# First two gelus ahead of the q/k norms' logarithm, and GpSimd sums the halves for the LayerNorm averages

**Profiler page.** How to read it: one execution, slowest core, us unless ns; L and a number is a source line. 1 busy time by engine, 2 the same in 40 slices (tenths; PEclk the granted TensorE clock), 3 DMA queues, 4 the chain that set the end, 5 groups by cost and what they waited for, 6 DMA issues and landing times.

```text
span 2440.2 us, 56170 instructions
## 1 busy us (share of the span) xinstructions
PE 2147.9 (88%) x22154; PEld 1400.6 (57%) x22154; DVE 1782.6 (73%) x5458; ACT 1042.4 (43%) x3122; POOL 623.6 (26%) x508
## 2 busy tenths in 40 slices
PE   6888888876999999588589999999999999999997
PEld 5777777764788888233245544454444544445443
DVE  5555555557778775789688888888877888878884
ACT  2333333331223232245345654555545555455552
POOL 0000000004223220552542333223332334422330
PEclk9999999999999999799689999999999999999999
DMA  3000000011332221441100000000000000000000
GB/s 146 12 12 12 10 12 12 13 44 42 83 114 83 86 82 31 123 126 44 70 14 14 1 9 13 13 13 1 1 5 1 19 14 18 14 10 18 14 18 18
DMA packets 64035, 84.35 MB, mean 35 GB/s; under 512 B 14564, under 2 KB 52024, under 8 KB 63784
## 3 DMA queue, kind: packets, MB, share of 16 engines
q1 hardware_dynamic: 57256, 63.65, 8.4%
q0 software_dynamic: 6528, 17.25, 2.4%
HBM read 59.38 MB, written 21.50 MB: 33 GB/s over the span
## 4 chain that ended last, share of the span: by engine, by line
PE 27%; DVE 18%; ACT 4%; issue 2%; POOL 0%; DMA 0%; SPq 0%; ACTq 0%; DVEq 0%; POOLq 0%
PE bank L1472 7%; PE bank L1488 4%; PE bank L1546 4%; PE bank L1445 3%; DVE qk_rows L1747 2%; DVE ss L1752 2%; PE bank L1522 2%; PE bank L1535 2%; DVE pr L1780 2%; PE bank L1501 2%; DVE pr L1793 1%; DVE pr L1792 1%; PE bank L1515 1%; PE bank L1513 1%; DVE pT L1798 1%
## 5 line engine op out<-in xcount | busy, mean ns | idle before, releaser
L1390 POOL TENSOR_TENSOR qk_rows<-qk_rows,rs 128x512 f32<-128x512 f32 x128 | 162.5, 1269 | 741.4 <-DVE rs L1751 741.4
L677 ACT ACTIVATE gelu<-p_h,b 128x360 f32<-128x360 f32 x192 | 107.6, 561 | 273.4 <-PE p_h L618 263.6
L1780 DVE CUSTOM_DVE_ANT_0 pr<-bank,mask 128x128 f32<-128x128 f32 (+1 forms) x512 | 158.5, 349 | 52.0 <-PE bank L1515 50.5
L1472 PE MATMUL bank<-xn_hi,w1f_hi 128*128 128x512 f16 (+1 forms) x352 | 136.8, 389 | 37.1 <-ACT on L1645 32.2
L241 ACT ACTIVATE t_f<-p_f 128x32 f32<-128x32 f32 x256 | 50.4, 197 | 268.0 <-PE p_f L169 268.0
L750 POOL DMA_INDIRECT rin<-h_rows,tok x72 | 108.5, 1507 | 205.7 <-PE p_t L604 168.2
L1445 PE MATMUL bank<-wqkv_hi,hs_hi 128*128 128x512 f16 x384 | 146.5, 382 | 13.1 <-DVE wqkv_lo L1281 13.1
L304 DVE SCALAR_TENSOR_TENSOR keep<-t_f,cell 128x32 f32<-128x32 f32 x256 | 49.4, 193 | 148.5 <-ACT t_f L241 148.5
L634 PE MATMUL p_y<-w_hi,hid_hi 128*120 128x256 f16 x576 | 157.1, 273 | 0.0
L634 PE MATMUL p_y<-w_hi,hid_lo 128*120 128x256 f16 x576 | 157.0, 273 | 0.0
L634 PE MATMUL p_y<-w_lo,hid_hi 128*120 128x256 f16 x576 | 157.0, 273 | 0.0
(11 more groups left out here) (306 smaller groups left out, 6804.7 us busy)
## 6 DMA issues: line engine op xcount, KB each, us to landing
w_raw<-in_L_ffn_W SPq DMA_DIRECT2D x16, 1024.0 KB, 9.2
expert_rows<-yout SPq DMA_DIRECT2D x24, 360.0 KB, 3.1
xt<-in_xT_tb SPq DMA_DIRECT2D x4, 1024.0 KB, 10.2
h_rows<-rows SPq DMA_DIRECT2D x32, 128.0 KB, 1.7
xr<-in_x_rows SPq DMA_DIRECT2D x8, 512.0 KB, 5.3
x_kept<-x SPq DMA_DIRECT2D x16, 256.0 KB, 3.2
x_chunk<-x_kept SPq DMA_DIRECT2D x16, 256.0 KB, 2.7
out_features<-x SPq DMA_DIRECT2D x16, 256.0 KB, 2.2
```

The costliest lines, as they stand in the source:

```text
L677: nc.scalar.activation(gelu[u % 3][:, :], p_h[u % 3][:, :], ACT.Gelu, bias=b1[c // CPE][:, j:j + 1], scale=1.0 / E_SCALE).then_inc(gelu_re ...
L1390: nc.gpsimd.tensor_tensor(t, t, rs[m % 2][:, :], ALU.add).then_inc(added, 1)
L1472: last = mm(out, w1[f // NP_][a][:, k, o:o + size], xn[b][:, k, :], start=(k == 0 and a + b == 0), stop=(k == KD - 1 and a == 1))
L1780: last = V.tensor_tensor_reduce(out=pr[g][b % 3][:, i:j], in0=bank[S_BANKS[g]][:, i:j], in1=mask[:, i:j], scale=-1.0, scalar=3e38, op0=ALU ...
```

**Old kernel.**

| | before |
|---|---|
| median of 3 runs | 2441.71 us (2441.01 to 2443.19) |
| the profiled execution's own time | 2442.18 us |
| its span in the profile | 2440.2 us |
| TensorE matmuls busy | 2147.9 us (88%) |
| VectorE busy | 1782.6 us (73%) |
| ScalarE busy | 1042.4 us (43%) |
| GpSimd busy | 623.6 us (26%) |
| granted TensorE clock, mean | 0.974 of full speed |

**Reference program.**

```python
def _layer(x, wqkv, qs, ksc, wo, lg, lb, w1, b1, w2, b2):
    h = shift_token(x)
    q, k, v = jnp.split(h @ wqkv, 3, axis=-1)
    q, k, v = (to_heads(q), to_heads(k), to_heads(v))   # 8 heads of 64
    q = l2norm(q) * qs
    k = l2norm(k) * ksc
    q, k = rotary_xpos(q, k)
    o = local_attention(q, k, v)                        # windows of 128
    x = x + o.transpose(0, 2, 1, 3).reshape(b, n, INNER) @ wo
    h = shift_token(x)
    mu = h.mean(-1, keepdims=True)
    var = h.var(-1, keepdims=True)
    h = (h - mu) / jnp.sqrt(var + 1e-05) * lg + lb
    a, g = jnp.split(h @ w1 + b1, 2, axis=-1)
    h = a * jax.nn.gelu(g, approximate=False)
    return x + h @ w2 + b2
```

**Patch.** In the turns with feed-forward, ScalarE loads the gelu set after the third value copy, does gelus 0 and 1, loads the logarithm and exponential set, does the norms' logarithm and exponential, and loads the gelu set again. The transposes of q and k on TensorE come as 2, 3 and 3 after chunks 3, 4 and 5 instead of 2 each after chunks 2 to 5, and ScalarE's copies of them follow the last gelus. GpSimd adds the two blocks of x into one, and later the two blocks of squares, and mean and variance are one product each.

```diff
+    x_sum = xn_raw[:, 0, :]
...
+        def add_halves(n, p):
+            pool.wait_ge(xmid_ready, 2 * n + 2)
+            nc.gpsimd.tensor_tensor(pair(x_sum), x_mid(0, p, 0), x_mid(1, p, 1), ALU.add).then_inc(halves_added, 1)
+
+        def add_squares(n):
+            pool.wait_ge(sqx_ready, n + 1)
+            nc.gpsimd.tensor_tensor(x_sum, x_sum, sqx[:, 1, :], ALU.add).then_inc(halves_added, 1)
+
         def body(n, att, ffn):
+            if ffn is not None:
+                add_halves(n - 1, ffn[1])
             if att is None:
+                add_squares(n - 1)
                 add_x1(n, ffn[1])
                 return
             l, p = att
             for m in range(2 * NQ):
+                if m == 1 and ffn is not None:
+                    add_squares(n - 1)
                 pool.wait_ge(rot_ready, 8 * n + m + 1)
...
-                if attends and c >= 2:
-                    for m in (2 * c - 4, 2 * c - 3):
+                if attends:
+                    for m in ((), (), (), (0, 1), (2, 3, 4), (5, 6, 7))[c]:
                         turn_qk(f + 1, m)
...
-            for k in range(KD):
-                last = mm(pair(bank[STAT_BANK][:, :]), mean_w[:, :], x_mid(k, p, k), start=(k == 0), stop=(k == KD - 1))
-            last.then_inc(mean_done, 1)
+            pe.wait_ge(halves_added, 2 * n + 1)
+            mm(bank[STAT_BANK][:, :], mean_w[:, :], x_sum, start=True, stop=True).then_inc(mean_done, 1)
 
         def variance(n):
-            pe.wait_ge(sqx_ready, n + 1)
-            for k in range(KD):
-                last = mm(bank[STAT_BANK][:, :], mean_w[:, :], sqx[:, k, :], start=(k == 0), stop=(k == KD - 1))
-            last.then_inc(var_done, 1)
+            pe.wait_ge(halves_added, 2 * n + 2)
+            mm(bank[STAT_BANK][:, :], mean_w[:, :], x_sum, start=True, stop=True).then_inc(var_done, 1)
...
                 if t == 0 and ffn is not None:
                     squares(f)
+                if t == 2 and ffn is not None:
+                    nc.scalar.preload_act_table_set("gelu_and_others")
+            if ffn is not None:
+                act.wait_ge(b1_ready, ffn[0] + 1)
+                gelus(f, 0, 2)
+                nc.scalar.preload_act_table_set("natural_log_exp_and_others")
             act.wait_ge(nrm_ready, 2 * n + 1)
             S(nrm[:, :, :, :], nrm[:, :, :, :], ACT.Ln).then_inc(nrm_ready, 1)
             act.wait_ge(nrm_ready, 2 * n + 2)
             wait(act, normed, 8 * n)
             S(rn[:, :, :, :], nrm[:, :, :, :], ACT.Exp, scale=-0.5).then_inc(rn_ready, 1)
+            if ffn is not None:
+                nc.scalar.preload_act_table_set("gelu_and_others")
...
-            if ffn is not None:
-                act.wait_ge(b1_ready, ffn[0] + 1)
-            for c in range(FK):
+            for c in range(2, FK):
                 if ffn is not None:
                     gelus(f, c, c + 1)
-                if 3 <= c < FK - 1:
-                    turned(2 * c - 6)
-                    turned(2 * c - 5)
+                if c == FK - 2:
+                    for m in range(4):
+                        turned(m)
             for m in range(4, 2 * NQ):
                 turned(m)
```

More of the change, by code:

```diff
@@ L1245, in transformer @@
     rinv_ready, oT_ready, wo_done, xmid_ready = (sem(n) for n in ("rinv_ready", "oT_ready", "wo_done", "xmid_ready"))
-    mean_done, xc_ready, sqx_ready, var_done, lnv_ready, rstd_ready, xn_ready = (sem(n) for n in ("mean_done", "xc_ready", "sqx_ready", "var_done", "lnv_ready", "rstd_ready", "xn_ready"))
+    mean_done, xc_ready, sqx_ready, var_done, rstd_ready, halves_added, xn_ready = (sem(n) for n in ("mean_done", "xc_ready", "sqx_ready", "var_done", "rstd_ready", "halves_added", "xn_ready"))
     g_done, a_done, g_ready, hh_ready, w2_done, x_done = (sem(n) for n in ("g_done", "a_done", "g_ready", "hh_ready", "w2_done", "x_done"))
@@ L1634, in norm_values @@
             act.wait_ge(var_done, n + 1)
-            S(lnv, bank[STAT_BANK][:, :], ACT.Ln, bias=eps[:, :]).then_inc(lnv_ready, 1)
-            act.wait_ge(lnv_ready, n + 1)
+            S(lnv, bank[STAT_BANK][:, :], ACT.Ln, bias=eps[:, :]).then_inc(rstd_ready, 1)
+            act.wait_ge(rstd_ready, 2 * n + 1)
             S(rstd, lnv, ACT.Exp, scale=-0.5).then_inc(rstd_ready, 1)
@@ L1825, in scale @@
         def scale(n, l):
-            dve.wait_ge(rstd_ready, n + 1)
+            dve.wait_ge(rstd_ready, 2 * n + 2)
             hi, lo, raw = xn
```

**Outcome.**

| | before | after |
|---|---|---|
| median of 4 runs | 2442.26 us (2441.01 to 2443.19) | 2391.44 us (2389.65 to 2392.26) |
| span of the profiled execution | 2440.2 us | 2389.7 us |

The account below looks back on a forecast made before the run. TensorE was taken to be fed in fits, each turn bound by VectorE's rotations, then a ScalarE chain. 0.4 and 2.6 us make 3.0 in 15 turns, 45 us, less about 1 in the last: 2398 us (2388 to 2416).

Parts of the forecast that it names:

- The gelus: Up projection: two gelus before the logarithm remove TensorE's 2.15 us wait, mostly the scores' 0.70 us too; 2.6 us counted.
- The eight normalizations of q and k on GpSimd just fit: On GpSimd they end near 1744.8 instead of 1743.55, before the last three transposes are asked for near 1745.1.
- The averages: Mean and variance: one product takes about 0.9 us off the mean, 0.4 counted; add hidden, variance's saving off the path.
- A gain counted as equal in all 15 turns: 3.0 us saved in each of the 15 turns that have both halves, 45 us in sum.
- The last turn: It has no products to hide the two GpSimd adds and pays about 1 us.
- The strongest way to slower: Later logarithm sets the scores, 1.1 us; both adds show, 0.5 us each: 2.1 us times 15, about 2473 us; chance 0.04.

**Why the prediction came out nearly right.**

The change took 50.8 us off 2442.3 us, 2391.4 us, where 2398 us were forecast (2388 to 2416). The main cause is the one that was named: TensorE no longer waits 2.15 us in each turn for the first gelu behind the norms' logarithm and a table load. With the first two gelus moved alone, the kernel took 2403.5 us instead of 2440.3. That the total came out this near is partly luck, as two misses of opposite sign cancelled: the 15 turns gained 3.81 us each instead of 3.0, some 12 us more in all, and six turns of the second layer gave 11.8 us back. Most of what is left, 7.1 us, is the clock, which was in no term.

- **The gelus, forecast at 2.6 us a turn: right.** With the new order of gelus, loads and transposes alone the usual turn went from 75.34 to 72.58 us, 2.76 us. The 2.15 us wait is gone, and the scores' wait for the copies fell from 0.70 to 0.26 us.
- **The eight normalizations of q and k on GpSimd just fit: right in the end, not in the parts.** They were forecast to end near 1744.8 us, 34.3 us into the turn as counted from attention's residual add (the forecast's own 1.1 us, added to 33.1, give 34.2), and end at 34.06, 0.26 us before TensorE reaches the last block. But the logarithm's result came only 0.14 us later than before, not 1.1, and the eight products took 10.34 us instead of 9.49. With the new order alone the result did come 1.19 us later; in the whole change the shorter averages bring forward by 1.06 us the TensorE products that the second gelu waits for. The grouping of the transposes is part of the gain: with them spread as before the change, the scores came 1.47 us later and the kernel took 2402.1 us instead of 2391.4.
- **The averages, forecast at 0.4 us of the mean's saving and nothing from the variance's, because VectorE was still rotating: this step failed.** Summing the two blocks on GpSimd, with one product each for mean and variance, was measured apart from the gelus. Alone the averages shorten the usual turn by 0.72 us, and on top of the new gelu order by 1.05 us (72.58 to 71.53). Besides VectorE there is a TensorE path, from the QKV products into the up projection. As long as TensorE sat waiting for a gelu, its time there was worth nothing; once that wait is gone it sets the scores, and the mean's 0.86 us and 0.20 us more at the variance (most of what its shorter product saves goes into waiting for GpSimd's add) count in full. The two halves of the change were counted as if they did not touch: they gained 36.8 and 4.9 us apart, and 50.8 together.
- **A gain counted as equal in all 15 turns: this failed in the second layer.** There the scores come 3.8 us earlier but six turns lose about 1.5 us of it, two of them 2.5 and 3.1 us, with a stretch at the lower clock behind it. GpSimd, late because it first adds the first block's output, makes its float16 subtraction just when VectorE scales the probabilities, and two scalings of 0.28 and 0.35 us take 1.09 and 1.20. With the subtraction moved ahead, and most of that addition left out, these turns took 71.5 us (one 71.7) as in the first layer and the kernel 2379.1 us, 12.4 us less; by the traces 11.6 us of it lie in these six turns. With that addition made in full, but the scalings 1.47 us later because the transposes were spread as before, the subtraction was all but over and nothing was lost there. The forecast shifted one engine's work by 3.8 us and did not ask what stood still beside it. The Trainium skill, page "SBUF — State Buffer", section "Who interferes with whom", has a VectorE scaling of this kind able to contend with GpSimd, one side blocking fully for the length of an instruction. The trace agrees: each slow scaling is about as long as one of the two subtractions (2.21 us for both).
- **The lower clock was not in the sum.** Before, four of 15 turns ran at 1.2 GHz for 3.4 us shortly behind the 2.15 us wait and were 7.1 us longer in all; those stretches are gone with the wait.
- **The last turn**, forecast to pay 1 us for adds that nothing hides, pays 1.4 us: near in size, for another reason. Only some 0.5 us are the adds, net of the shorter products; 0.9 us are VectorE's two scalings by the LayerNorm gain, 2.33 us instead of 1.41, beside GpSimd's addition of the first block's output. With that addition cut short they took 1.41 us again.
- **The strongest way to slower** (2473 us: the later logarithm sets the scores, and both adds show) did not happen: the normalizations ended 1.0 us later in the turn than before and still in time, and the mean's add is hidden.

The averages alone gained 4.9 us in the median (2.7 to 7.3 by the interval), and 10.3 us between the two traced executions. The other executions of that kernel show a granted clock of 0.972 to 0.974 instead of 0.975 (two at 0.856 left out), which points to more time at the lower clock; where in the program stays open, as only one was traced.

**What to carry to other kernels.**

Here a saving on an engine that waits was worth nothing until the wait was gone, and then it counted in full: judge two edits of one path together, by the path that is left when both are done. When a stage moves earlier, look at what the other engines do at its new time: here GpSimd's subtraction came 0.3 to 1.8 us later, and VectorE moved 3.8 us forward into it. In four of 15 turns TensorE's wait of 2.15 us was followed by 1.7 to 2.0 us lost to the clock, so taking a wait away can return more than its length.

**What the runs showed of the hardware.**

- After a TensorE wait of 2.15 to 2.49 us in an otherwise busy stretch, products ran at 1.2 GHz in some turns and not in others: in the traces of the kernel before and of the one with the averages alone, 7 of 30 turns show it in the up projection, each 1.5 to 2.0 us longer for it. In the traces of the changed kernel and of its three variants with the gelus first, where that wait is gone, none of 60 turns does. In the attention of the second layer it also came behind shorter waits, of 1.29 and 1.67 us and, in one turn, of 0.54 and 0.75 us. Which turns it takes looked arbitrary (4, 8, 10, 15 and 1, 4, 11).
- VectorE's scaling of 128x128 float32 within SBUF went from 0.28 to 1.09 us beside a GpSimd subtraction, while the masking that reads PSUM kept its 0.29 and 0.42 us beside GpSimd's cast a microsecond earlier in the same turn. GpSimd's pair of subtractions took 2.21 us there, and 2.83 us in the first layer's turns, where it began beside VectorE's gating.
- A table load took 1.283 us every time, and an activation whose input was ready started 0.01 us after it. With four loads a turn instead of two, and mean and variance as before the change, the scores still came 2.75 us earlier; ScalarE was busy for 45% of that span.
